# Image 0's attention: the eight tap sets of a group dealt 3, 1, 2, 2 instead of 3, 1, 1, 3 over its four blocks of queries

**Trace summary.** One profiled execution on the slowest core, in us unless ns is written; L12 is line 12 of the kernel. 1 busy time (PEld: TensorE's weight loads), 2 busy tenths in 40 slices (PEclk: granted clock), 3 DMA queues, 4 the chain that ended last, 5 costly groups with the idle time before them and its releaser, 6 DMA issues. The chain is left out here.

```text
span 17070.8 us, 323938 instructions
## 1 busy us (share of the span) xinstructions
PE 12032.0 (70%) x122174; PEld 8533.0 (50%) x122174; DVE 10179.4 (60%) x16112; ACT 5672.3 (33%) x11457; POOL 7559.0 (44%) x7580
## 2 busy tenths in 40 slices
PE   2322222644444517998999999997799999999997
PEld 1000000311111103777777777775488888888885
DVE  3666666566666752777777777776244444444445
ACT  0000000000000001555555555553166666666663
POOL 3777777677777751555555556553000000000000
PEclk8666666877777758999999999998899999999999
DMA  5333333433333332233333333232200000000001
GB/s 151 103 103 111 116 102 103 129 105 105 105 105 109 104 99 94 76 84 84 82 83 83 84 83 84 82 84 84 79 3 3 3 3 3 3 4 3 3 3 51
DMA packets 649418, 1238.25 MB, mean 73 GB/s; under 512 B 333458, under 2 KB 365202, under 8 KB 644556
## 3 DMA queue, kind: packets, MB, share of 16 engines
q0 software_dynamic: 360960, 994.30, 20.2%
q1 hardware_dynamic: 239584, 206.73, 4.0%
q10 hardware_dynamic: 47488, 17.32, 0.4%
HBM read 1135.86 MB, written 117.63 MB: 73 GB/s over the span
## 5 line engine op out<-in xcount | busy, mean ns | idle before, releaser
L1436 DVE TENSOR_REDUCE at_ntop<-at_p_s 128x1 f32<-128x1024 f32 x2060 | 2519.4, 1223 | 2909.2 <-PE at_p_s L1239 2707.8
L1253 PE MATMUL at_p_mix<-at_mixw,at_prob 128*128 128x128 f32 x32768 | 4136.3, 280 | 0.4 <-issue 0.3
L1253 PEld LDWEIGHTS at_p_mix<-at_mixw,at_prob 128*128 128x128 f32 x32768 | 3993.2, 195 | 248.0 <-issue 19.7
L1385 ACT ACTIVATE at_att<-at_p_mix 128x512 f32<-128x512 f32 x4096 | 2423.2, 596 | 3370.2 <-PE at_p_mix L1253 3369.5
L1197 POOL DMA_INDIRECT at_G<-tab_b,at_idx x2368 | 2578.1, 1089 | 721.4 <-issue 712.0
L453 POOL DMA_INDIRECT db_G<-tab_b,db_idx x2368 | 2357.6, 996 | 778.5 <-issue 721.0
L1239 PE MATMUL at_p_s<-at_ksb,at_qt_h 128*128 128x512 f16 x8240 | 2179.9, 388 | 470.5 <-ACT at_prob L1374 367.8
L453 POOL DMA_INDIRECT da_G<-tab_a,da_idx x2176 | 2194.6, 1009 | 704.6 <-issue 663.4
L1374 ACT ACTIVATE at_prob<-at_p_s,at_bias 128x1024 f32<-128x1024 f32 x2060 | 2294.5, 1114 | 66.8
L1279 PEld LDWEIGHTS at_p_net<-at_att,at_vsb 128*64 128x64 f32 x65536 | 1987.1, 139 | 311.8 <-issue 311.6
L1279 PE MATMUL at_p_net<-at_att,at_vsb 128*64 128x64 f32 x65536 | 2092.7, 224 | 0.0
(11 more groups left out here) (245 smaller groups left out, 11707.7 us busy)
## 6 DMA issues: line engine op xcount, KB each, us to landing
at_tapw<-in_l_tap_b POOLq DMA_DIRECT2D x320, 160.0 KB
db_G<-tab_b,db_idx POOLq DMA_INDIRECT x2368, 2.7
at_G<-tab_b,at_idx POOLq DMA_INDIRECT x2368
da_G<-tab_a,da_idx POOLq DMA_INDIRECT x2176, 2.7
at_tapw<-in_l_tap_b POOLq DMA_DIRECT2D x192, 128.0 KB
tab_b<-fimg SPq DMA_DIRECT2D x16, 1089.0 KB
xh<-gn_xout SPq DMA_DIRECT2D x8, 2048.0 KB, 6.3
v<-qkv_vs SPq DMA_DIRECT2D x16, 1024.0 KB, 4.6
```

The lines of the kernel that those rows point to most:

```text
L1253: last = nc.tensor.matmul(p_mix[:, m % MIXB, t, :], prob[:, j % 2, keys:keys + PT], mixw[:, j % 2, keys // CH, :, :].rearrange("p h q -> p ...
L1385: nc.scalar.activation(att[:, j, m * MB:(m + 1) * MB, :, :].rearrange("p t h q -> p (t h q)"), p_mix[:, m % MIXB, :, :].rearrange("p t k - ...
L1436: nc.vector.tensor_reduce(ntop[:, parity, c:c + 1], p_s[:, c % 2, :], AX.X, ALU.max, negate=True).then_inc(chunk_top, 1)
```

**Timings so far.**

| What | Value |
|---|---|
| time, median of 3 runs | 17096.14 us (17078.37 to 17113.93) |
| the profiled execution's own time | 17072.48 us, span 17070.8 us |
| image 0's attention, 7000 to 8000 us | PE busy 906.92 us, VectorE 777.19 us, GpSimd 581.76 us, granted TensorE clock 0.96 |
| image 1's attention (no side work), 13700 to 14700 us | PE busy 984.10 us, VectorE 424.78 us, granted TensorE clock 1.00 |
| waits of TensorE, 7000 to 11600 us | 313.6 us of score matmuls for the exponentials (109 times), 101.6 us of the projection for the rectified values (51 times) |
| wait of VectorE for a gather, 7000 to 11600 us | 325.1 us (190 times) |

**Reference program.**

```python
# attention (image 0): 8 heads, 16 channels of key, 64 of value, N = 4096 pixels
q, k, v = conv1x1(x, wq, bq), conv1x1(x, wk, bk), conv1x1(x, wv, bv)
...
# deformable stage (image 1): 25 taps for the first 64 channels, 49 for the others
val = corner(y0i, x0i, (1 - ly) * (1 - lx)) + corner(y0i, x0i + 1, (1 - ly) * lx) \
    + corner(y0i + 1, x0i, ly * (1 - lx)) + corner(y0i + 1, x0i + 1, ly * lx)
return jnp.einsum('bckhw,ck->bchw', val, w.reshape(C, K))
```

**Modification.** The third set of block j = 3 moves to block j = 2. Block 2 now handles sets 4 and 5, block 3 sets 6 and 7; blocks 0 and 1 keep 0, 1, 2 and 3. In a block with two sets the second is weighed after the queries' part and summed after `weights`; the third place, between `weights` and the last maximum, is used by block 0 alone. The guards of the third set are split off from those of the second. No instruction is added or removed.

```diff
-            SETS_OF = ((0, 1, 2), (3,), (4,), (5, 6, 7))
+            SETS_OF = ((0, 1, 2), (3,), (4, 5), (6, 7))
...
                         weights(n + 1, (j + 1) % 2, step)
                         if side and len(sets) > 1:
                             sum_taps(i, sets[1], step)
+                        if side and len(sets) > 2:
                             weigh(i, sets[2], step)
                             join_corners(sets[2], step)
                         top(n + 2, j % 2, 1, step)
-                        if side and len(sets) > 1:
+                        if side and len(sets) > 2:
                             sum_taps(i, sets[2], step)
```

**Estimate beforehand.** TensorE was taken to pace image 0's attention, stalling on late exponentials and VectorE's maxima before them. Added 7.5 less 2.4 us gives 5.1 us a pair, times 32 pairs 163 us; slightly reduced, 17240 us, range 17130 to 17340 us.

**Effect.** The kernel now needs 0.98% more time.

The changed kernel took 17266.65 us (median of four runs, 17243.58 to 17283.4) against 17095.68 us before: ratio 1.0098, 95% interval 1.0085 to 1.0111, some 171 us slower. The forecast was 17240 us.

A forecast was written before the change was run, and what follows sets the result against it.

The forecast's parts named there:

- the gather wait of block 3: Block 3, third set: VectorE's 3.15 us wait for its gather holds up no score of blocks 2 and 3.
- What the lighter block 3 gives back: Next group's start: VectorE enters less late, saving 2.4 us of a 4.56 us stall, once per pair.
- What block 2 costs: Block 2, second set ahead of the last maxima: 4.1 us in one group, 3.4 us in the other, 7.5 us a pair.
- a second wait behind the first: Block 2: summing ahead of the next maximum adds about 1.1 us to the 3.0 us stall from weighing and joining.
- The other side, not slower: Earlier gathers remove the 4.56 us stall and its like in the other group: about 17080 us; faster 0.10, within 0.2% 0.12.

**Why the prediction was right, and which of its steps were off.**

**The main cause.** The change put a set's weighing and joining (3.03 us, 9136.67 to 9139.70 us) ahead of the next-to-last maximum of block 2. That maximum feeds the exponential which must be done before TensorE may write the score that opens block 3, and the chain had no slack: the score follows the maximum's start by 2.84 us before and after. Block 2 has no weighted values that TensorE could do meanwhile. So the opening score of block 3, which did not wait before, waits 3.15 us in the pair's first group and 2.25 us in its second, and in most pairs the matmuls behind the wait run slower. Two runs show that it is this place. With the set kept in block 2 but handled behind the block's last maximum, both waits are gone and the kernel took 16996.35 us, 108 us less than the unchanged one. With no set moved, but plain reads of nearly the same length put in that place, it took 17337.5 us, 233 us more.

**That the gather wait of block 3 is not worth its size: right.** The forecast said that VectorE's 3.15 us wait for the third set of block 3 held up no score of blocks 2 and 3. In the 28 pairs before the change no score that opens block 3 waited. The waits for gathers fell from 325.1 to 176.5 us in a stretch of 4600 us while the time rose; with the set behind the block's last maximum they stood at 272.1 us, more than with the change, and that kernel was faster than the unchanged one.

**What the lighter block 3 gives back: right in kind, not in its place.** Forecast were 2.4 us a pair, once per pair, from a VectorE that enters the next group less late. In the change the stretch from block 3 of the first group to block 1 of the second fell from 55.08 to 51.57 us, 3.5 us. But 2.1 us of this came back in the next stretch: from the projection in the second group's block 1 to the score that opens block 3, TensorE's work took 18.39 us instead of 16.32 us, at a granted clock of 0.90 instead of 1.00. The forecast had no term for that. With 0.5 us from the first group's blocks 0 to 2, some 2.0 us a pair are left. With the set behind the block's last maximum, the kernel's whole gain of 108 us is 3.4 us a pair; by its trace about half of that, 1.6 us, stands in this place. The rest comes between block 3 of the second group and block 2 of the next pair's first, where the forecast had put nothing.

**What block 2 costs: right in kind, a little too small.** Forecast were 4.1 us in the first group and 3.4 us in the second, 7.5 us a pair. In the change's trace the waits of the two scores and the slower matmuls between them add 4.7 and 3.7 us, 8.4 us a pair. Less the 2.0 us this is 6.4 us, the difference of the two profiled executions; by the medians it is 171 us by 32 pairs, 5.3 us, where the forecast had 7.5 less 2.4 us, 5.1 us. The plain reads, which move no set, cost 233 us by 32 pairs, 7.3 us. So the size of either term is known only to about 1 us a pair. That the forecast's total of 163 us stood so near the measured 171 us is in part luck: the gain in its stretch was 1.1 us larger than its term, and slower work behind the projection, which it did not name, took 2.1 us of that gain away.

**The step that failed: a second wait behind the first.** The forecast added some 1.1 us a group for a wait at the score after the opening one, because the summing delays the last maximum. In the first group of the changed kernel there is no such wait in any of 27 pairs: behind the 3.15 us wait the granted clock of TensorE was 0.64 over 4.7 us (in the pair shown), the 22 matmuls that took 3.1 us before took 4.7 us, and these 1.6 us cover the later maximum. In the second group, behind its 2.25 us wait, it was the same in 15 of 27 pairs; in the other 12 the clock stayed at 1.00, and the second wait came, 1.02 us long. With the summing alone moved behind the last maximum the kernel took 17257.03 us, no different from the change within the intervals. So the term is real where the clock holds; where the clock falls, slower matmuls stand in its place and cost more, 1.6 us. The Trainium skill's page "TensorE: Matmul & The Clock Gate", in "Part 1: The HAM clock gate", says that a gate holds the array at 1.2 or 2.4 GHz by how busy it has recently been. The trace agrees with the two levels: a mean of 0.64 lies between half and full, the four score matmuls behind the wait took 1.89 us against 1.03 us, and the clock was back at 1.00 in the next window.

**The other side, not slower: it did not come.** It would have needed the whole wait in the second group's block 1, 4.56 us in one pair, and its like in the first group to vanish. In the change the first was 1.86 us in the mean, where it had been 4.74 us, but the projection of the same block then waited 2.27 us, where it had waited 0.66 us: part of the recovered time came back as another wait on VectorE. The first group's blocks 0 and 1 gained 0.4 us in all.

**What to carry to other kernels.**

When side work is spread over an engine's schedule, count the work ahead of each result that the pacing engine waits for, not the work per block: the same two sets in the same block made the kernel 171 us slower or 108 us faster, by whether the second stood ahead of or behind the block's last two maxima. Look for a place behind the last such result, followed by a stretch in which the pacing engine has other work. A wait of the helping engine, however often it stands in the profile, is worth only what it passes on to the pacing engine.

**What the runs showed of the hardware.**

A wait of TensorE of 2 to 3 us can cost half as much again, or more, in slower matmuls behind it, and its length alone did not decide it. In the change the score that opens block 3 in the second group waited 2.25 us in each of 27 pairs. In 15 of them the granted clock fell behind the wait, to a mean of 0.64, and the next 22 matmuls took 4.75 us; in the other 12 it stayed at 1.00 and they took 3.25 us. What decides between the two, these runs do not show.
